# A graph layer on one core: gather table P in fp32 and built first, gathers that wait for P alone, six gather buffers, first bias in the silu

## The chip, the core and the metric

One core of one Trainium2 chip runs the whole program. The metric is device time in microseconds (us), the median of three runs. A profiled execution of the same program gives a trace; its engines are PE (TensorE matmuls, with PEld for its weight loads), DVE (VectorE), ACT (ScalarE), POOL (GpSimd) and SP (SyncE, which only issues transfers here).

## The reference, cut to what matters

The graph has 6250 nodes with 128 features and 100000 edges, sorted by `dst`. The part that the change touches is the first layer's message: for each edge, two rows of `x` and a radial function of the distance pass through a first linear map.

```python
radial = _gaussian_smearing(distances)
row, col = (edge_index[0], edge_index[1])
edge_features = jnp.concatenate([x[row], x[col], radial], axis=-1)
h = silu(edge_features @ Wm1 + bm1)
h = silu(h @ Wm2 + bm2)
messages = h @ Wm3 + bm3
out = jax.ops.segment_sum(messages, col, num_segments=x.shape[0])
...
u = silu(jnp.concatenate([x, out], axis=-1) @ Wu1 + bu1)
...
mean_src = jax.ops.segment_sum(edge_attr, src, num_segments=N) / cnt_src
```

Since `x[row] @ Wm1[0:128]` is row `row` of the table P = x Wm1[0:128], and likewise Q = x Wm1[128:256] for `col`, both tables are computed once and their rows are fetched per edge.

## The kernel before

**Prologue.** ACT's queue loads `x` in four pieces of 12 blocks (a block is 128 nodes, there are 49) and a last block. PE transposes the edge indices (line 518) and, when all of `x` is there (`lx`), the 49 blocks of `x` (line 526), which ACT copies to `xT`. After the range checks of the indices on DVE and the products of the small weights (lines 545 to 549), PE makes P and Q together, one 128x256 product per block (line 557), and adds the first bias `bm1` to the Q half with a bf16 product of ones (line 559). ACT copies Q to a staging tile and splits P into three bf16 parts together with DVE and POOL (lines 382 to 388, 393 and 502); the three parts together carry the fp32 value. SP writes both tables to memory, two blocks at a time (line 347). A row of `ptab` holds 3 x 128 bf16 values, 768 bytes. All five engines then pass `settled`, which waits for both tables and for all else that the prologue makes.

**First layer.** The edges come in 196 chunks of 512. A loop over ticks `t` runs on every engine, each with its own lag. For chunk `i`, POOL issues four gathers, `indirect_dma_start` of 128 rows of P each, at tick `i` (line 1046), into one of `NGP` = 4 buffers `gp`; it waits until PE has used the chunk that had the buffer (`h1p`). PE adds up in one bank, at tick `i + 3`, the product of Q's window and the radial part (`qw` and `rad`, line 1294), and the gathered rows, turned by products with an identity matrix: three bf16 products per 128 edges, 12 per chunk (line 1298). This raises `h1p`; ACT then applies the silu (line 1077). At tick `i + 5` comes the second product (line 1285), later the sums by `dst` (line 1258). Nodes whose edges are done are updated in pairs of blocks between the chunks.

**Second layer.** From tick 190 on, rows of `edge_attr` are loaded (8 buffers), multiplied on DVE, summed on ACT (line 939), and written by POOL with four scatters per chunk to tables in memory (line 928). The scatters stand behind all gathers in POOL's order: POOL issues 784 gathers and then 784 scatters. A last stage behind the last scatter ends the program.

Between engines there are only semaphores; the order on each engine is the written one. The gathers' wait and its place:

```python
def layer_pool(e):
    settled(e)
    for t in TICKS:
        i = chunk(t, 0)
        if i is not None:
            e.wait_ge(s["h1p"], i + 1 - NGP)
            for n in range(4):
                G.indirect_dma_start(...)      
    for i in range(RE):
        rows_pool(e, i)                        
```

Of the kernel before, what the change touches and what calls it, by code (L numbers as in the profile page):

```python
# [3 lines left out]
P = 128  # L4
NB = 49
NP = NB * P
ME = 512
# [10 lines left out]
NE, NGP, NOD, NST = 8, 4, 4, 8  # L18
# [101 lines left out]
def make_fills():  # L120

    out = []
    for g, (_, k, mn, mnl) in enumerate(GROUPS):
# [9 lines left out]
USED = {"z0": 2, "zx": 1, "z1": 1, "brow": 64, "cst": 16, "risrc": 48, "ridst": 48, "lx": 80, "ld": 224, "c0": 1, "c1": 5,  # L133
        "b3": 48, "r0": 13, "rt": 8, "r1": 8, "r2": 12, "xt": 13, "xtc": 13, "r3": 8, "bsr": 1, "relrow": 4, "rd": 96, "rb": 1,
        "rel": 2, "flag": 1, "c2": 5, "wt": 2, "c3": 1, "wready": 1, "pq": 25, "p1a": 25, "p1b": 25, "p2a": 25, "p2b": 12, "p3": 13,
# [17 lines left out]
class Region:  # L153
# [4 lines left out]
    def take(self, shape, dt, words):  # L158
# [12 lines left out]
PRO = ("z0", "zx", "z1", "brow", "cst", "risrc", "ridst", "lx", "ld", "c0", "c1", "b3", "r0", "rt", "r1", "r2", "xt", "xtc",  # L171
       "r3", "bsr", "relrow", "rd", "rb", "rel", "flag", "c2", "wt", "c3", "wready", "pq", "p1a", "p1b", "p2a", "p2b", "p3",
       "acc0", "lim") + tuple(f"pt{i}" for i in range(NST))
# [15 lines left out]
def gnn_kernel(nc, A, out):  # L189
# [10 lines left out]
    with ctx:  # L200
# [50 lines left out]
        bcol = sb("bcol", [P, 3])  # L251
        vbc = sb("vbc", [P, H])
        bias3 = sb("bias3", [P, 4, H], bf16)
# [16 lines left out]
        ptab, qtab = dr("ptab", [NP, 3 * H], bf16), dr("qtab", [NP, H])  # L270
# [13 lines left out]
        relrow, qrow, mrow = [take(ra, [2, ME], bf16) for _ in range(3)]  # L284
        mds0 = take(ra, [4, M])
        mn, mx, bs = take(ra, [2]), take(ra, [2]), take(ra, [2])
        bsr = take(ra, [2, P])
        lims, limok = take(ra, [2, M])[0:1], take(ra, [2, M])[0:1]
        ones1 = take(ra, [1])
        brow, bres, bpart = take(ra, [4, H])[0:1], take(ra, [2, 4 * H])[0:1], take(ra, [3, 4 * H], bf16)[0:1]  # L290
        stg = [take(ring, [2, 3 * H], bf16) for _ in range(NST)]
        stq = [take(ring, [2, H]) for _ in range(NST)]
        stf = [take(ring, [2, H]) for _ in range(NST)]
# [11 lines left out]
        def prologue_sp(e):  # L305
            for j, nm in enumerate(("bm1", "bm2", "bu1", "bi2")):
                SP.dma_start(brow[0:1, j, :], A["L0_gnn_" + nm].rearrange("(o f) -> o f", o=1)).then_inc(s["brow"], 16)
            e.wait_ge(s["z0"], 2)
# [4 lines left out]
            for dst, src in ((wm1a[:, :, :], A["L0_gnn_Wm1"][0:256, :].rearrange("(a p) f -> p a f", p=P)),  # L313
                             (wm3, A["L0_gnn_Wm3"]),
                             (wu1[:, :, :], A["L0_gnn_Wu1"].rearrange("(a p) f -> p a f", p=P)),
                             (wu2, A["L0_gnn_Wu2"]),
                             (wi1, A["L0_gnn_Wi1"])):
                SP.dma_start(dst, src).then_inc(s["ld"], 16)
            for j, nm in enumerate(("bm3", "bu2", "bi1")):
                SP.dma_start(bcol[:, j:j + 1], A["L0_gnn_" + nm].rearrange("(p o) -> p o", o=1)).then_inc(s["ld"], 16)  # L320
# [10 lines left out]
            for k in range(3):  # L331
                SP.dma_start(bias3[k:k + 1, :, :].rearrange("o a f -> o (a f)"), bpart[0:1, k, :]).then_inc(s["b3"], 16)
            e.wait_ge(s["relrow"], 2)
            for n, m0 in SPANS:
                SP.dma_start(reld[m0:m0 + n, :], relrow[0:n, m0 // P, :]).then_inc(s["rd"], 16)
            e.wait_ge(s["relrow"], 4)
# [3 lines left out]
            for q in range(25):  # L340
                nq = min(2, NB - 2 * q)
                if q % 2 == 0:
                    e.wait_ge(s["p3"], q // 2 + 1)
                else:
                    e.wait_ge(s["p2b"], (q + 1) // 2)
                for tb, sg in ((ptab, stg), (qtab, stq)):
                    SP.dma_start(tb[2 * q * P:(2 * q + nq) * P, :].rearrange("(i p) f -> p i f", p=P),
                                 sg[q % NST][:, 0:nq, :]).then_inc(s[f"pt{q % NST}"], 16)

        LD, RI, LX = 14 * 16, 3 * 16, 5 * 16  # L350
        PT = [32 * ((25 - i + NST - 1) // NST) for i in range(NST)]

        def tables_done(e):
            for i in range(NST):
                e.wait_ge(s[f"pt{i}"], PT[i])

        def sums_of(sg, nq):
            return sg[:, 0:nq].rearrange("p i (k f) -> p i k f", k=3)

        def halves_of(q, nq):  # L360

            return banks[1 + q % 4][:, 0:256 * nq].rearrange("p (i a f) -> p i a f", i=nq, a=2)

        def prologue_act(e):
            S.dma_start(cst[:, :], A["consts"][:, 0:NCST]).then_inc(s["cst"], 16)
            S.dma_start(lims.rearrange("o a m -> o (a m)"), A["consts"][0:1, NCST:NCST + 2 * M]).then_inc(s["lim"], 16)
            for b0 in range(0, FULL, 12):
                S.dma_start(x_sb[:, b0:b0 + 12, :], A["x"][b0 * P:(b0 + 12) * P, :].rearrange(
                    "(b p) f -> p b f", p=P)).then_inc(s["lx"], 16)
            e.wait_ge(s["zx"], 1)  # L370
            S.dma_start(x_sb[0:N - FULL * P, FULL, :], A["x"][FULL * P:N, :]).then_inc(s["lx"], 16)
            for q in range(13):
                nq = min(4, NB - 4 * q)
                e.wait_ge(s["xt"], q + 1)
# [1703 lines left out]
```

## Time and profile before

| what | us |
| --- | --- |
| runs (median, lowest, highest of 3) | 2219.43 (2217.99, 2221.95) |
| profiled execution, device time | 2222.41 |
| its span, first to last instruction | 2220.6 |
| busy in the span: PE, PEld | 1695.2, 1449.0 |
| busy in the span: DVE, ACT, POOL | 1637.6, 1278.6, 1517.3 |

The device time of the profiled execution is 1.8 us over its span, and 3.0 us over the median of the runs. Busy time is the time in which an engine had an instruction under way; instructions that only issue a transfer on SP or ACT, or that wait, are not in it.

### The profile page before, as it was taken

To read this page: it belongs to the slowest core of one execution; us is meant where nothing else is said; L and a number is where in the kernel's file an instruction comes from. 1 tells how busy PE (TensorE), PEld (TensorE's weight loads), DVE (VectorE), ACT (ScalarE), POOL (GpSimd) and SP (SyncE) were. 2 spreads that over 40 slices of the span, in tenths; PEclk is the share of its full clock that TensorE was granted. 3 is DMA by queue.
4 is the path that set the end of the run, shared out by engine and by line. 5 is a ranking of instruction groups with operands and counts; after the bars stand their busy time and mean duration, and the time that the engine had idled before them with its cause. 6 is when DMAs were issued, how large, how long until landed. Compare 5 with 4: busy or idle time off the path is not lost.

```text
span 2220.6 us, 45733 instructions
## 1 busy us (share of the span) xinstructions
PE 1695.2 (76%) x13152; PEld 1449.0 (65%) x13316; DVE 1637.6 (74%) x5020; ACT 1278.6 (58%) x3986; POOL 1517.3 (68%) x1585
## 2 busy tenths in 40 slices
PE   3587888888888888887774333999898998999740
PEld 3366766666766676666664333788788887888740
DVE  5587787788888888888764543588896665777677
ACT  1587777777877777997743533466673332333142
POOL 0467777777777777777677777777777777777500
PEclk8799999999999999999975555598998897989975
DMA  3668777787644445444463444789897888899712
GB/s 101 190 169 203 178 197 186 182 201 194 153 130 129 131 128 133 128 124 131 128 164 112 110 113 129 196 243 249 245 251 226 237 243 230 250 255 260 228 53 59
DMA packets 367314, 386.86 MB, mean 174 GB/s; under 512 B 68069, under 2 KB 297106, under 8 KB 367056
## 3 DMA queue, kind: packets, MB, share of 16 engines
q1 hardware_dynamic: 297874, 250.76, 43.6%
q0 software_dynamic: 62720, 129.76, 20.0%
q10 hardware_dynamic: 6462, 3.34, 0.6%
q8 instruction: 110, 1.80, 0.3%
q14 instruction: 148, 1.21, 0.2%
HBM read 288.93 MB, written 91.97 MB: 172 GB/s over the span
## 4 chain that ended last, share of the span: by engine, by line
POOL 31%; DVE 19%; PE 15%; issue 14%; DMA 12%; DVEq 3%; SPq 2%; ACT 2%; ACTq 1%; POOLq 0%
POOL ra L1046 17%; POOL gtab L928 14%; DMA rt<-bpar 4%; PE bank L1607 4%; DMA gtab<-ring,idx 3%; DVEq L746 3%; DMA ra<-ptab,gis 2%; PE bank L1001 2%; DVE ring L1158 2%; PE bank L1592 2%; DVE ring L1168 1%; PE bank L1584 1%; SPq L1399 1%; DVE ring L1173 1%; DVE bank L1182 1%
## 5 line engine op out<-in xcount | busy, mean ns | idle before, releaser
L1046 POOL DMA_INDIRECT ra<-ptab,gis x784 | 747.0, 953 | 263.4 <-issue 239.7
L928 POOL DMA_INDIRECT gtab<-ring,idx x784 | 761.6, 971 | 239.0 <-issue 226.8
L1001 PEld LDWEIGHTS bank<-ring 128*128 128x128 f32 x1568 | 262.6, 243 | 174.3 <-issue 128.9
L1001 PE MATMUL bank<-ring 128*128 128x78 f32 x1568 | 264.6, 326 | 136.4 <-DMA ring<-in_edge_attr 82.0
L1298 PEld LDWEIGHTS bank<-identb,ra 128*128 128x128 bf16 x2352 | 143.0, 99 | 233.4 <-DMA ra<-ptab,gis 178.9
L1298 PE MATMUL bank<-identb,ra 128*128 128x128 bf16 x2352 | 167.5, 222 | 95.9 <-DMA ra<-ptab,gis 95.3
L1258 PE MATMUL bank<-ring 128*128 128x78 f32 x1568 | 214.3, 281 | 14.7 <-DVE ring L1150 9.1
L1285 PE MATMUL bank<-wm,ring 128*128 128x128 f32 x1568 | 214.4, 281 | 5.8 <-issue 0.2
L1285 PEld LDWEIGHTS bank<-wm,ring 128*128 128x128 f32 x1568 | 214.0, 198 | 6.2
L1258 PEld LDWEIGHTS bank<-ring 128*128 128x128 f32 x1568 | 200.0, 198 | 21.0 <-DVE ra L1143 14.9
L1059 ACT ACTIVATE ring<-bank 128x512 f32<-128x512 f32 x196 | 116.2, 593 | 153.1 <-PE bank L1285 152.4
L945 ACT ACTIVATE ring<-ring 128x128 f32<-128x128 f32 x536 | 159.1, 299 | 78.3 <-DVE ring L977 77.8
L1607 PE MATMUL bank<-ring 128*128 128x130 f32 x1312 | 189.3, 298 | 17.3 <-DVE ra L1533 12.2
L1434 ACT ACTIVATE ring<-bank,attb 128x4 f32<-128x4 f32 x134 | 35.1, 262 | 258.4 <-PE bank L1594 257.9
L1607 PEld LDWEIGHTS bank<-ring 128*128 128x128 f32 x1312 | 170.1, 206 | 20.8 <-DVE ra L1533 14.6
L939 ACT ACTIVATE ring<-ring 128x206 f32<-128x206 f32 x248 | 89.6, 363 | 151.3 <-DVE ring L987 151.3
L1592 PE MATMUL bank<-cst,rt 128*128 128x1 f32 x1072 | 149.0, 260 | 13.6 <-ACT ring L945 13.3
L977 DVE TENSOR_TENSOR ring<-ring,bank 128x512 f32<-128x512 f32 x196 | 133.1, 679 | 33.5 <-DMA ring<-in_edge_attr 33.5
L1592 PEld LDWEIGHTS bank<-cst,rt 128*128 128x128 f32 x1072 | 145.3, 210 | 18.6 <-ACT ring L945 18.4
L1294 PE MATMUL bank<-ra,ring 128*128 128x512 f32 x264 | 142.9, 624 | 18.9 <-DVE ra L1217 18.7
L1499 DVE TENSOR_SCALAR rt<-rt,cst 128x512 bf16<-128x512 bf16 x134 | 50.5, 377 | 141.2 <-DMA rt<-bpar 141.1
L1584 PE MATMUL bank<-rt 128*128 128x512 bf16 x337 | 112.5, 438 | 39.9 <-DVE ring L974 22.7
(285 smaller groups left out, 3877.1 us busy)
## 6 DMA issues: line engine op xcount, KB each, us to landing
ring<-in_edge_attr SPq DMA_DIRECT2D x196, 256.0 KB, 4.8
ring<-gtab SPq DMA_DIRECT2D x89, 393.0 KB
gtab<-ring SPq DMA_DIRECT2D x36, 687.8 KB
ra<-in_edge_weight SPq DMA_DIRECT2D x132, 128.0 KB
rt<-srcm SPq DMA_DIRECT2D x134, 125.0 KB
ring<-gtab SPq DMA_DIRECT2D x49, 327.5 KB
ring<-reld SPq DMA_DIRECT2D x196, 78.0 KB
ring<-gtab SPq DMA_DIRECT2D x49, 262.0 KB
```

What stands on the lines that cost most here:

```text
L928: G.indirect_dma_start(out=gtab[group_of(i)][:, :], out_offset=bass.IndirectOffsetOnAxis(ap=idx[:, n, i:i + 1], axis=0), in_=row[i % NE][: ...
L945: k = S.activation(prod[i % NPR][:, n, 0:H], prod[i % NPR][:, n, 0:H], ACT.Identity, accum_out=lgs[i % 2][:, n:n + 1])
L977: k = V.tensor_tensor(v[:, :, 0:H], row[i % NE][:, :, 0:H], attp.rearrange("p (o f) -> p o f", o=1).to_broadcast([P, 4, H]), ALU.mult)
L1001: k = T.matmul(bk[:, 256:256 + W], row[i % NE][:, n, 0:H], od2[i % NO2][:, n, :], start=(first and n == 0), stop=(n == 3), skip_group_chec ...
L1046: G.indirect_dma_start(out=gp[i % NGP][:, n, :], out_offset=None, in_=ptab[:, :], in_offset=bass.IndirectOffsetOnAxis(ap=gis[:, n, i:i + 1 ...
L1258: k = T.matmul(small_bank(t)[:, 0:W], val[i % NVAL][:, n, :], ohd[i % NOD][:, n, :], start=(n == 0), stop=(n == 3), skip_group_check=True)
L1285: k = T.matmul(bk[:, n * P:(n + 1) * P], h1[i % 2][:, n * P:(n + 1) * P], wm2[:, :], start=False, stop=True, skip_group_check=True)
L1294: T.matmul(bk[:, :], qw[i % NQW], rad[i % NRD], start=True, stop=False, skip_group_check=True)
L1298: k = T.matmul(bk[:, n * P:(n + 1) * P], v[:, n, u * H:(u + 1) * H], identb[:, :], start=False, stop=(u == 2), skip_group_check=True)
L1584: k = T.matmul(banks[(1, 2)[i % 2]][:, :], w, lkr[i % NLK], start=(j == 0), stop=(j == 2), skip_group_check=True)
L1592: T.matmul(row_bank(i)[:, 384 + n:385 + n], lmk[i % NMK][:, n * P:(n + 1) * P], onec, start=False, stop=True, skip_group_check=True)
L1607: k = T.matmul(bk[:, j * (H + 2):(j + 1) * (H + 2)], coh1[(u - 4) % NCO][:, j * nk + n, :], ct[(u - 4) % NCT][:, j * nk + n, 0:H + 2], sta ...
```

## The change

1. The table P is one fp32 row of 128 values (512 bytes) in place of three bf16 parts. The splitting work on ACT, DVE and POOL goes.
2. The prologue is reordered: each piece of `x` has its own semaphore (`pt0` to `pt4`), the weights of P and Q (`wm1a`, `pt5`) are loaded before the edge indices, and PE makes four blocks of P right behind the transposes of those four blocks. The transposes of the `dst` indices stand in the middle of this. Q comes behind all of P, four blocks at a time, and then the products of the small weights. SP writes P (13 transfers), then the relative indices, then Q (13 transfers), then the two other index tables.
3. `layer_pool` waits for P (`tp`), the gather indices (`r2`) and the end of a few prologue steps whose memory the gather buffers take, in place of `settled`. The other engines keep `settled`.
4. `NGP` is 6.
5. `bm1` is a column that the first silu adds. The 49 products of line 559 go.
6. In the layer, 4 fp32 products with the fp32 identity take the place of the 12 bf16 products per chunk.

```diff
-NE, NGP, NOD, NST = 8, 4, 4, 8
+NE, NGP, NOD = 8, 6, 4
...
-        ptab, qtab = dr("ptab", [NP, 3 * H], bf16), dr("qtab", [NP, H])
+        ptab, qtab = dr("ptab", [NP, H]), dr("qtab", [NP, H])
...
+            for q in range(13):
+                nq = min(4, NB - 4 * q)
+                e.wait_ge(s["pv"], q + 1)
+                SP.dma_start(ptab[4 * q * P:(4 * q + nq) * P, :].rearrange("(i p) f -> p i f", p=P), stp[q][:, 0:nq, :]).then_inc(
+                    s["tp"], 16)
             e.wait_ge(s["relrow"], 2)
...
+            for j in range(4):
+                S.dma_start(x_sb[:, 12 * j:12 * j + 12, :], A["x"][12 * j * P:(12 * j + 12) * P, :].rearrange(
+                    "(b p) f -> p b f", p=P)).then_inc(s[f"pt{j}"], 16)
...
+            for t in range(14):
+                q = t
+                if q < 13:
+                    nq = min(4, NB - 4 * q)
+                    e.wait_ge(s["xt"], q + 1)
+                    S.copy(xT[:, 4 * q * P:(4 * q + nq) * P], banks[5 + q % 2][:, 0:nq * P]).then_inc(s["xtc"], 1)
+                q = t - 1
+                if q >= 0:
+                    nq = min(4, NB - 4 * q)
+                    e.wait_ge(s["pp"], q + 1)
+                    S.copy(stp[q][:, 0:nq, :].rearrange("p i f -> p (i f)"), banks[(0, 7)[q % 2]][:, 0:nq * P]).then_inc(s["pv"], 1)
...
         def layer_pool(e):
-            settled(e)
+            e.wait_ge(s["tp"], 13 * 16)
+            e.wait_ge(s["r2"], 3)
+            e.wait_ge(s["b3"], 48)
+            e.wait_ge(s["rb"], 1)
+            e.wait_ge(s["c1"], 5)
+            e.wait_ge(s["r3"], 5)
...
-                    S.activation(h1[i % 2], banks[(1, 5)[i % 2]][:, :], ACT.Silu).then_inc(s["h1"], 1)
+                    S.activation(h1[i % 2], banks[(1, 5)[i % 2]][:, :], ACT.Silu, bias=bcol[:, 3:4]).then_inc(s["h1"], 1)
...
-                        for u in range(3):
-                            k = T.matmul(bk[:, n * P:(n + 1) * P], v[:, n, u * H:(u + 1) * H], identb[:, :], start=False,
-                                         stop=(u == 2), skip_group_check=True)
+                        k = T.matmul(bk[:, n * P:(n + 1) * P], v[:, n, :], ident, start=False, stop=True, skip_group_check=True)
```

Three places show how the order moves. The first is PE's start of the prologue. Before, both sets of index transposes (L518) come first and the transposes of `x` (L526) wait for all of it (`lx`):

```order
L518 MATMUL bank<-cst,ra 128x128 [waits r0,cst]
L518 MATMUL bank<-cst,ra 128x128 x7
L518 MATMUL bank<-cst,ra 128x68 x8
L518 MATMUL bank<-cst,ra 128x128 [waits r1,r0]
...
L526 MATMUL bank<-cst,rx 128x128 [waits zx,lx]
L526 MATMUL bank<-cst,rx 128x128 x7
L526 MATMUL bank<-cst,rx 128x128 [waits xtc]
```

Now the transposes of `x` (L506) follow the first set of indices (L496), wait for one piece each (`pt0`, `pt1`), and alternate with the products of P (L515):

```order
L496 MATMUL bank<-cst,ra 128x68 x8
L506 MATMUL bank<-cst,rx 128x128 [waits zx,pt0]
L506 MATMUL bank<-cst,rx 128x128 x7
L515 MATMUL bank<-wm1a,rt 128x128 [waits xtc,pt5]
L515 MATMUL bank<-wm1a,rt 128x128 x3
L506 MATMUL bank<-cst,rx 128x128 x4
L515 MATMUL bank<-wm1a,rt 128x128 [waits xtc]
L515 MATMUL bank<-wm1a,rt 128x128 x3
L506 MATMUL bank<-cst,rx 128x128 [waits pt1]
```

P moved ahead of the second set of indices, of the base products and of Q, which is behind them now. The second place is POOL's first gathers. Before, they wait for all that `settled` names, and 16 calls are free of `h1p`:

```order
L393 TENSOR_TENSOR ring<-ring 128x2x128 [waits p1b] x12
L393 TENSOR_TENSOR ring<-ring 128x128 [waits p1b]
L1046 DMA ra<-ptab,gis 128x384 [waits xt,rd,pt0,b3,pt1,ld,pt2,z1,pt3,wready,pt4,c2,pt5,c0,pt6,flag,pt7,rel,r2]
L1046 DMA ra<-ptab,gis 128x384 x15
L1046 DMA ra<-ptab,gis 128x384 [waits h1p]
```

Now there is nothing ahead of them on POOL, and 24 calls are free of `h1p`:

```order
L2006 UNCONDITIONAL_BRANCH [waits barrier_Pool_Activation_PE_DVE_SP_gather]
L1038 DMA ra<-ptab,gis 128x128 [waits rb,c1,b3,r3,r2,tp]
L1038 DMA ra<-ptab,gis 128x128 x23
L1038 DMA ra<-ptab,gis 128x128 [waits h1p]
L1038 DMA ra<-ptab,gis 128x128 x3
```

The names `xt`, `rd`, `ld`, `wready`, `flag` and `rel` are gone from POOL's wait; PE and the others still wait for them. The third place is the end of SP's prologue, now:

```order
L338 DMA ptab<-ring 128x4x128 [waits pv] x12
L338 DMA ptab<-ring 128x128 [waits pv]
L342 DMA reld<-ra 128x512 [waits relrow]
L342 DMA reld<-ra 68x512
L346 DMA qtab<-ring 128x4x128 [waits qv] x12
L346 DMA qtab<-ring 128x128 [waits qv]
L350 DMA srcq<-ra 128x512 [waits relrow]
L351 DMA srcm<-ra 128x512
L350 DMA srcq<-ra 68x512
L351 DMA srcm<-ra 68x512
```

The four writes of the index tables stood ahead of both tables before; they are behind Q now, and `settled` waits for them (`rd`).

## Rows read from the trace of the kernel before

**Rows 1.** POOL's waits, whole span: us in total, times, longest us.
```profile
POOL gtab L928 <- issue: 226.8, 744, 0.3
```

**Rows 2.** POOL by line: duration ns min/median/max, first and last start us.
```profile
L1046 POOL DMA_INDIRECT ra<-ptab,gis x784: 940/946/1206, 90.9 to 1093.4; - x196
L928 POOL DMA_INDIRECT gtab<-ring,idx x784: 965/969/1156, 1094.6 to 2093.9; - x196
```

**Rows 3.** POOL's timeline, first gathers: start us, us, what, [idle before <-releaser].
```profile
117.79 0.94 POOL L1046 DMA_INDIRECT ra<-ptab,gis  x1 [6.91 <-PE bank L1298]
...
128.04 0.95 POOL L1046 DMA_INDIRECT ra<-ptab,gis  x1 [0.30 <-issue]
```

**Rows 4.** POOL's timeline, last gathers, with every long wait.
```profile
1041.73 0.94 POOL L1046 DMA_INDIRECT ra<-ptab,gis  x1 [3.82 <-PE bank L1298]
...
1072.90 0.94 POOL L1046 DMA_INDIRECT ra<-ptab,gis  x1 [1.36 <-PE bank L1298]
...
1079.81 0.95 POOL L1046 DMA_INDIRECT ra<-ptab,gis  x1 [2.21 <-PE bank L1298]
...
1089.61 0.95 POOL L1046 DMA_INDIRECT ra<-ptab,gis  x1 [5.09 <-PE bank L1298]
```

**Rows 5.** The chain that ended last, prologue: start us, us, what.
```profile
42.71 0.97 DVE rel L460
...
52.36 0.43 PE bank L546 x2
...
87.69 1.69 DMA qtab<-ring
```

**Rows 6.** PE's timeline, first chunk's gathered rows.
```profile
116.03 1.49 PE L1298 MATMUL bank<-identb,ra 128*128 128x128 bf16 x12
```

**Rows 7.** ACT's timeline in the prologue.
```profile
24.26 1.28 ACT L375 ACT_TABLE_LOAD   x1 [24.26 <-issue]
...
36.35 4.75 ACT L375 COPY rt<-bank 128x512 f32<-128x512 f32 x8 [0.27 <-PE bank L526]
```

**Rows 8.** PE's timeline in the prologue.
```profile
17.89 2.85 PE L518 MATMUL bank<-cst,ra 128*128 128x128 f32 x16 [17.89 <-DVE ra L429]
...
30.76 9.90 PE L526 MATMUL bank<-cst,rx 128*128 128x128 f32 x49 [1.64 <-DMA rx<-in_x]
```

**Rows 9.** PE's weight loads for the transposes of x (four per 512 columns).
```profile
30.76 1.57 PEld L526 LDWEIGHTS bank<-cst,rx 128*128 128x128 f32 x8 [1.84 <-DMA rx<-in_x]
...
37.67 0.42 PEld L526 LDWEIGHTS bank<-cst,rx 128*128 128x128 f32 x4 [0.26 <-ACT rt L375]
```

**Rows 10.** Windows: us, busy (count) of PE, PEld, DVE, ACT, POOL, granted PEclk, DMA, GB/s.
```profile
57.00:82.00 25.00, 24.95 (x138) 18.11 (x136) 12.99 (x33) 21.46 (x69) 7.39 (x11) 1.00 0.83 244
84.50:114.00 29.50, 1.80 (x18) 1.05 (x18) 17.41 (x65) 8.73 (x6) 15.43 (x16) 0.50 0.48 137
```

**Rows 11.** PE and PEld by line, 450 to 850 us: busy us, mean ns, idle before.
```profile
L1285 PE MATMUL bank<-wm,ring 128*128 128x128 f32 x640 | 84.2, 274 | 2.3
L1298 PE MATMUL bank<-identb,ra 128*128 128x128 bf16 x972 | 68.4, 220 | 43.6 <-DMA ra<-ptab,gis 43.2
...
L1285 PEld LDWEIGHTS bank<-wm,ring 128*128 128x128 f32 x640 | 83.7, 191 | 2.3
...
L1298 PEld LDWEIGHTS bank<-identb,ra 128*128 128x128 bf16 x972 | 57.2, 98 | 102.7 <-DMA ra<-ptab,gis 89.5 <-issue 13.1
```

**Rows 12.** ACT by line, 450 to 850 us, a function with a bias.
```profile
L1064 ACT ACTIVATE ra<-ra,cst 64x512 f32<-64x512 f32 x54 | 36.3, 711 | 3.0 <-DMA ra<-in_edge_weight 2.3
```

**Rows 13.** PE's timeline, starts of three chunks in a row after a late gather.
```profile
248.28 1.02 PE L1294 MATMUL bank<-ra,ring 128*128 128x512 f32 x2
...
255.67 1.02 PE L1294 MATMUL bank<-ring 128*128 128x512 f32 x2
```

**Rows 14.** Timelines of ACT and POOL: last row sum, first scatter, both of row chunk 8.
```profile
1121.60 0.19 ACT L939 ACTIVATION_READ_ACCUMULATOR ring<-ring 128x1 f32 x1
...
1135.61 0.97 POOL L928 DMA_INDIRECT gtab<-ring,idx  x1 [0.30 <-issue]
```

More of the change, by code:

```diff
@@ L350, in gnn_kernel @@
-        LD, RI, LX = 14 * 16, 3 * 16, 5 * 16
-        PT = [32 * ((25 - i + NST - 1) // NST) for i in range(NST)]
-        def tables_done(e):
[L354 to L362, printed above, removed]
+        LD, RI = 14 * 16, 3 * 16
+        PT = 16
@@ L390, in table_third @@
-        def table_third(eng, q):
-            nq = min(2, NB - 2 * q)
-            v = sums_of(stg[q % NST], nq)
-            return eng.tensor_tensor(v[:, :, 2, :], stf[q % NST][:, 0:nq, :], v[:, :, 1, :], ALU.subtract)
+                e.wait_ge(s["qp"], q + 1)
+                S.copy(stq[q][:, 0:nq, :].rearrange("p i f -> p (i f)"), banks[1 + q % 4][:, 0:nq * P]).then_inc(s["qv"], 1)
         def prologue_pool(e):
-            for q in range(0, 25, 2):
-                e.wait_ge(s["p1b"], q + 1)
-                table_third(G, q).then_inc(s["p3"], 1)
+            pass
@@ L539, in prologue_pe @@
             i.then_inc(s["rb"], 1)
+            e.wait_ge(s["r1"], 8)
+            for q in range(13):
+                e.wait_ge(s["qv"], q - 3)
+                for j in range(min(4, NB - 4 * q)):
+                    b = 4 * q + j
+                    i = T.matmul(banks[1 + q % 4][:, j * P:(j + 1) * P], xT[:, b * P:(b + 1) * P], wm1a[:, 1, :], start=(j == 0),
+                                 stop=True, skip_group_check=True)
+                i.then_inc(s["qp"], 1)
             e.wait_ge(s["ld"], LD)
+            e.wait_ge(s["pv"], 13)
             for j, w in enumerate((wm3, wu2)):
@@ L680, in gnn_kernel @@
         ra.off = NB * (H + 2) + FREE
-        gp = [take(ra, [4, 3 * H], bf16) for _ in range(NGP)]
+        gp = [take(ra, [4, H]) for _ in range(NGP)]
         rad = [take(ra, [ME]) for _ in range(4)]
@@ L1623, in gnn_kernel @@
         gwb, grad = [take(ring, [2, ME]) for _ in range(2)]
-        ggp, ggq = take(ring, [4, 3 * H], bf16), take(ring, [4, H])
+        ggp, ggq = [take(ring, [4, H]) for _ in range(2)]
         gh1 = take(ring, [ME])
@@ L1746, in general_act @@
                 e.wait_ge(g["h1p"], m + 1)
[L1747 removed]
+                S.activation(gh1[:, :], banks[1][:, :], ACT.Silu, bias=bcol[:, 3:4]).then_inc(g["h1"], 1)
                 e.wait_ge(g["h2p"], m + 1)
```

163 lines of the change are left out of this document (66 added, 97 removed).

## The prediction

> **What bounds the kernel now.** Read POOL first, by its waits and by its two lines. POOL issues 784 gathers and then 784 scatters. The gathers run from 90.9 to 1093.4 us and the scatters from 1094.6 to 2093.9 [rows 2]. Between scatters POOL never idles longer than 0.3 us, and the 0.3 us before nearly every call ends by "issue", that is by nothing that another engine does [rows 1]. So the two call rates are POOL's own. The call at 128.04 is the first of chunk 6 (call 24, counted from 0), the one at 1041.73 the first of chunk 187 (call 748), and 3.82 - 0.30 us of the stretch is a wait for PE [rows 3, 4]: (1041.73 - 3.52 - 128.04) / 724 = 1.257 us a gather, 5.03 us a chunk. A scatter takes (2093.9 - 1094.6) / 783 = 1.276 us.
>
> Then read where POOL does wait. Its timeline shows one wait of 6.91 us at 117.79, when the first four buffers are full and PE has not yet used chunk 0, and four at the end of the gathers, 3.82, 1.36, 2.21 and 5.09 us, when PE falls behind [rows 3, 4]. Less the usual 0.3 each, that is 6.6 and 11.3 us. The account closes: 90.9 + 784 x 1.257 + 17.9 = 1094.3. What follows the start of the last scatter is 2220.6 - 2093.9 = 126.7 us.
>
> Last, ask whether another engine is close to POOL's rate. Between 450 and 850 us PE sits idle 43.2 us in front of the gathered rows, over 80 chunks [rows 11]: 0.54 us a chunk. After one late gather PE starts a chunk at 248.28 and the next but one at 255.67 [rows 13]: when the data are there, the layer does a chunk in 3.70 us, against POOL's 5.03. POOL sets the pace, and the time is the start of chunk 6's gather, plus what POOL waits later, plus fixed calls and tail.
>
> **When the tables are ready.** Before, all of x is awaited until 30.76, its transposes end at 40.66, and the base products release DVE at 42.71 [rows 8, 5]; P and Q come last and the last write of Q lands at 87.69 + 1.69 = 89.4 [rows 5]. That opens `settled`.
>
> Now PE starts with the src transposes, 17.9 to 20.7 [rows 8], and two groups of four x transposes (0.79 each while slow, from 1.57 for eight [rows 9]). The first P waits for the first copy of `xT`, and ACT is free only after its table load, 25.54 [rows 7]; a copy is 0.59 (4.75 for eight [rows 7]), so P begins near 26.2. A group of four P products costs 4 x 0.43 = 1.72 at the low clock (one fp32 product of 128 columns, two passes [rows 5]) and 1.05 at the high one (84.2 us for 80 groups of line 1285 [rows 11]). With its transposes (0.42 fast [rows 9]) a step is 2.5 or 1.47 us. ACT's two copies, 1.2 us, fit inside. The x transposes before were slow from 30.76 and fast by 37.67 (four loads go from 0.79 to 0.42 [rows 9]); I take 5.5 us for this, so P's steps to 31.7 are slow. Two slow steps, the rest of a third, two fast ones, the dst transposes at about 1.5 (half of 2.85), six fast steps and the short last block come to 47.3 us. The copy, an issue of 0.45 and a landing of 1.7 [rows 5] bring P to memory near 50, and the first gather, 1.5 us behind the landing as before (89.4 to 90.9), to about **52**.
>
> Behind P come the base products (2.0 us, from 40.66 to 42.71), Q (twelve groups of 1.05 and one block: 12.9) to 62.2, copy and write (1.1), four index writes of about 0.45 behind it on SP, and a landing of 1.7: `settled` opens near **67**, 22.4 us earlier than 89.4. The products of the small weights behind Q (four of 0.43 and a few DVE copies) end no later. The dst transposes in the middle of P delay DVE's index work, but that waits for the base products in any case (42.71 [rows 5], now near 49); its end is off the path as long as it takes less than the 13 us of Q.
>
> **The gathers.** Chunk 0's rows are through PE at 116.03 + 1.49 = 117.5, 28.1 us after `settled` [rows 6]. Nothing in that stretch changes (DVE's preparation, the distances, ACT's zeroing, the radial part), except four fp32 products for twelve bf16: +0.2 while slow. So now 67 + 28.3 = 95.3. The early gathers run from 52 to 52 + 24 x 1.257 = 82.2; POOL then waits 13 us. That wait is the old 6.6 us one grown, and it hides any error of the gathers' start below 13 us. Chunk 6 starts at 95.6 instead of 128.04: **32.4 us** earlier, of which 22.4 is `settled` and 10.1 the two more buffers (two chunks).
>
> The late waits: with six buffers chunk 187 needs what chunk 185 needed before. Carrying the starts forward without the four waits, chunk 195 would start at 1078.3 on the old scale, needing chunk 189, which PE ends near 1073. All four waits go: **11.3 us**.
>
> **What it costs.** PE: 1.05 - 68.4 / 81 = +0.21 us a chunk [rows 11], under the 0.54 of waiting; if that cover were gone it would be 196 x 0.21 = 41 us. The bias in the silu: no row has that form. A pass of 512 columns takes 0.594 us without a bias [rows 7] and 0.711 in the function with one [rows 12], so from nothing to 0.12 us a chunk; ACT is busy 58% of the span and waits for PE behind each chunk, which hides either. Removed on ACT, DVE and POOL: the splits, already counted by the new prologue. A gather call of 512 bytes of fp32 is not in the trace: between 0.946 (768 bytes) and 0.969 (a scatter of 524 bytes) [rows 2], so from 0 to 784 x 0.023 = 18 us; a smaller row giving a shorter call has no row for it, the smaller scatter being the longer one. I take 0, since it is the same operation and direction. The scatters start 11 us earlier against the layer: for chunk 8 the row sum is ready at 1121.79 and the scatter starts at 1135.61, 13.8 us of slack [rows 14], the least of the first sixty; 11.3 and some 3 us of slower PE use it up, so I set 2 us, between 0 and 5.
>
> **Sum.** First scatter 95.6 + 190 x 5.03 + 2 = 1053.3, before 1094.6: 41.3 us earlier. Profiled 2222.4 - 41.3 = 2181; that execution was 3.0 above the median, so **2178 us** against 2219.43. A difference within 0.2% (4.4 us) is about what a measurement here can't tell from none.
>
> **Rivals.**
> *A slow clock through the prologue.* After 84.5 the granted clock is 0.50 (the 1.2 GHz level) while PE mostly waits; when it works on without a pause it is 1.00 (2.4 GHz) [rows 10]. If PE's short waits for ACT and for pieces of x hold it low all through, P ends near 26.2 + 12 x 2.5 + 2.9 = 59, Q takes 22 us, and `settled` gains 2 us or so in place of 22: about 21 us less, 2199. For it: the work begins cold. Against it: P's steps follow each other without a gap once ACT copies. The Trainium skill, "TensorE: Matmul & The Clock Gate", section "What's actually happening", says that the throttled clock is the default and activity releases it. By that rule the rise comes at some point of this loop; the rows show one rise from the loads' times [rows 9] and one level of 1.00 in steady work [rows 10].
>
> *The late waits stay as waits for row sums.* If the last ticks of the layer, not the buffers, set the end of that stage, the 11.3 us come back: 2189.
>
> *Dearer gathers.* The upper bound above, 18 us less: 2196.
>
> *PE becomes the bound: slower.* If the fp32 rows' weight loads do not run beside the products, a chunk pays 8 x (0.191 + 0.131) = 2.58 us for 0.84 now, +1.7, less 0.54: 1.2 x 196 = 235 us, and the gain gone from +0.75 a chunk on. Against it: line 1285 has this very form, and its 84 us of loads lie beside 84 us of products [rows 11]. The same page, section "Weight-path perf modes", says that fast weight load is off for fp32. A bf16 load here takes 98 ns and an fp32 one 191, so by that rule loads alone go from 1.18 to 1.53 us a chunk, +0.35, still under 0.54.
>
> *No change.* POOL's head start becomes waiting because the layer keeps its own pace near 5.03: 2219. The 3.70 us a chunk [rows 13] and PE's waits for the gathered rows [rows 11] speak against it.
>
> **Chances.** Forecast 0.62, own range 2166 to 2190; slow clock 0.13; row sums 0.10; dearer gathers 0.07; slower 0.04; no change 0.04. The range, 2164 to 2201, holds the first four but for the worst of the slow clock. All these four are faster by over 0.2%: 0.92; same 0.04; slower 0.04.
>
> **What would show it.** First gather near 52; `settled` near 67; one wait of some 13 us before call 24, near 95; then none over 1 us up to the first scatter near 1053; gather calls still at 0.946; 4 products of line 1285's cost per chunk. It is wrong if P waits for something other than PE (the pieces of x), if the clock stays low, or if POOL waits inside the layer.

## The result, and the profile after

The changed kernel takes **2169.04 us** (median of 8 runs, 2166.35 to 2170.56), the kernel before 2219.57 (8 runs beside them, 2217.99 to 2221.95): a ratio of 0.9771, 95% interval 0.9761 to 0.9782. It is 50.5 us faster; the forecast was 2178, range 2164 to 2201. The profiled execution took 2171.94 us for a span of 2169.9, at a mean granted clock of 0.87.

The span is 50.7 us shorter than before. POOL's two lines, by duration (ns min/median/max) and first and last start, say where, beside [rows 2]:

```profile
L1038 POOL DMA_INDIRECT ra<-ptab,gis x784: 940/944/1894, 50.9 to 1052.5; - x196
L915 POOL DMA_INDIRECT gtab<-ring,idx x784: 954/958/1093, 1053.7 to 2044.4; - x196
```

The first scatter starts 1094.62 - 1053.74 = 40.9 us earlier (forecast 41.3). The scatters then run at (2044.37 - 1053.74) / 783 = 1.265 us in place of 1.276, which is 8.7 us more that no term of the forecast held: a call's median went from 969 to 958 ns. The tail behind the start of the last scatter is 125.5 us, 1.1 us less than before. 40.9 + 8.7 + 1.1 = 50.7.

POOL's timeline (start, us, what, [idle before <-releaser]), at the places of [rows 3, 4]:

```profile
50.89 1.89 POOL L1038 DMA_INDIRECT ra<-ptab,gis  x1 [50.44 <-DMA ptab<-ring]
...
81.61 0.94 POOL L1038 DMA_INDIRECT ra<-ptab,gis  x1 [0.30 <-issue]
95.61 0.94 POOL L1038 DMA_INDIRECT ra<-ptab,gis  x1 [13.05 <-PE bank L1289]
...
1052.50 0.94 POOL L1038 DMA_INDIRECT ra<-ptab,gis  x1 [0.30 <-issue]
1053.74 0.98 POOL L915 DMA_INDIRECT gtab<-ring,idx  x1 [0.30 <-issue]
```

Twenty-four early calls, one wait of 13.05 us, call 24 at 95.61, and then no wait over 0.3 us to the first scatter. POOL's waits over the whole span (us in total, times, longest) leave nothing else beside the usual 0.3 us of a call [rows 1]; the ten waits for PE are the long one and nine of 0.3 us:

```profile
POOL gtab L915 <- issue: 221.7, 727, 0.3
POOL ra L1038 <- DMA ptab<-ring: 50.4, 1, 50.4
POOL ra L1038 <- PE bank L1289: 15.8, 10, 13.1
```

The prologue, all engines on one timeline (SPq is the issue of a DMA by SyncE), to be set against [rows 5, 6]:

```profile
27.32 2.05 PE L515 MATMUL bank<-wm1a,rt 128*128 128x128 f32 x8 [3.81 <-ACT rt L373]
...
35.68 1.06 PE L515 MATMUL bank<-wm1a,rt 128*128 128x128 f32 x8
...
46.03 1.39 PE L515 MATMUL bank<-wm1a,rt 128*128 128x128 f32 x10
...
48.54 11.21 PE L535 MATMUL bank<-wm1a,rt 128*128 128x128 f32 x98
...
63.63 0.38 SPq L351 DMA_DIRECT2D srcm<-ra  x1
...
68.23 0.29 DVE L1087 COPY bank<-cst 128x128 f32<-128x128 f32 x1 [5.91 <-DMA srcm<-ra]
...
93.66 1.68 PE L1289 MATMUL bank<-cst,ra 128*128 128x128 f32 x8
```

P is built from 27.3 to 47.4, Q to 59.75, `settled` opens at 68.1, and chunk 0's rows are through PE at 95.33. The granted clock in P's loop, by windows (us, then busy time of PE, PEld, DVE, ACT, POOL, granted clock, DMA share, GB/s):

```profile
27.00:33.50 6.50, 6.18 (x29) 6.21 (x30) 0.32 (x1) 3.00 (x6) 0.00 (x0) 0.50 0.18 49
34.00:47.50 13.50, 13.50 (x126) 13.42 (x124) 8.53 (x24) 9.82 (x19) 0.00 (x0) 1.00 0.59 166
```

Low (1.2 GHz) to about 33.5, then full (2.4 GHz). From 450 to 850 us, the fp32 rows and the silu with its bias (busy us, mean ns, idle before), beside [rows 11, 12]:

```profile
L1289 PE MATMUL bank<-cst,ra 128*128 128x128 f32 x648 | 89.4, 281 | 28.8 <-DMA ra<-ptab,gis 28.6
...
L1289 PEld LDWEIGHTS bank<-cst,ra 128*128 128x128 f32 x648 | 81.5, 191 | 81.4 <-DMA ra<-ptab,gis 66.6 <-issue 14.5
L1069 ACT ACTIVATE ring<-bank,bcol 128x512 f32<-128x512 f32 x80 | 55.0, 688 | 13.7 <-PE bank L1289 12.6
```

And row chunk 8, last row sum and first scatter, on ACT's and POOL's timelines, beside [rows 14]: the lead fell from 13.8 to 1094.29 - 1090.63 = 3.7 us, and was not used up.

```profile
1090.44 0.19 ACT L926 ACTIVATION_READ_ACCUMULATOR ring<-ring 128x1 f32 x1
...
1094.29 0.96 POOL L915 DMA_INDIRECT gtab<-ring,idx  x1 [0.30 <-ACT ring L926]
```

### The profile page after: what moved, and what is told of

The parts are those of the page before. It is cut to its first block, busy times and chain, and to the rows that moved or that the text cites. A ratio compares the mean times of both kernels' runs of the same rounds, so it can differ in the third digit from the quotient of the medians.

```text
span 2169.9 us, 44116 instructions
## 1 busy us (share of the span) xinstructions
PE 1716.6 (79%) x12418; PEld 1493.5 (69%) x12581; DVE 1619.1 (75%) x4983; ACT 1279.9 (59%) x3937; POOL 1504.2 (69%) x1572
## 4 chain that ended last, share of the span: by engine, by line
DVE 28%; POOL 23%; issue 12%; PE 11%; DMA 11%; DVEq 6%; SPq 3%; ACT 2%; POOLq 0%; ACTq 0%
POOL gtab L915 12%; POOL ra L1038 12%; DVEq L733 5%; DMA gtab<-ring,idx 4%; DMA rt<-bpar 4%; PE bank L1597 4%; DVE ring L1150 3%; DVE ring L1160 3%; DVE ring L1165 2%; PE bank L988 2%; DVE bank L1174 2%; DVE ring L1171 2%; DVE ring L1155 2%; PE bank L1582 2%; DVE ring L1152 1%
## 5 line engine op out<-in xcount | busy, mean ns | idle before, releaser
L915 POOL DMA_INDIRECT gtab<-ring,idx x784 | 752.8, 960 | 239.1 <-issue 221.7
L988 PE MATMUL bank<-ring 128*128 128x78 f32 x1568 | 264.7, 326 | 120.6 <-DMA ring<-in_edge_attr 73.1
L1289 PEld LDWEIGHTS bank<-cst,ra 128*128 128x128 f32 x1568 | 203.0, 193 | 147.9 <-DMA ra<-ptab,gis 83.2
L1289 PE MATMUL bank<-cst,ra 128*128 128x128 f32 x1568 | 213.2, 279 | 34.5 <-DMA ra<-ptab,gis 34.1
L1250 PE MATMUL bank<-ring 128*128 128x78 f32 x1568 | 205.6, 275 | 22.4 <-DVE ring L1142 16.0
L1277 PEld LDWEIGHTS bank<-wm,ring 128*128 128x128 f32 x1568 | 209.2, 194 | 5.8
L1069 ACT ACTIVATE ring<-bank,bcol 128x512 f32<-128x512 f32 x196 | 134.8, 688 | 29.0 <-PE bank L1289 26.2
```

The lines of the kernel that those rows point to most:

```text
L915: G.indirect_dma_start(out=gtab[group_of(i)][:, :], out_offset=bass.IndirectOffsetOnAxis(ap=idx[:, n, i:i + 1], axis=0), in_=row[i % NE][: ...
L988: k = T.matmul(bk[:, 256:256 + W], row[i % NE][:, n, 0:H], od2[i % NO2][:, n, :], start=(first and n == 0), stop=(n == 3), skip_group_chec ...
L1069: S.activation(h1[i % 2], banks[(1, 5)[i % 2]][:, :], ACT.Silu, bias=bcol[:, 3:4]).then_inc(s["h1"], 1)
L1250: k = T.matmul(small_bank(t)[:, 0:W], val[i % NVAL][:, n, :], ohd[i % NOD][:, n, :], start=(n == 0), stop=(n == 3), skip_group_check=True)
L1277: k = T.matmul(bk[:, n * P:(n + 1) * P], h1[i % 2][:, n * P:(n + 1) * P], wm2[:, :], start=False, stop=True, skip_group_check=True)
L1289: k = T.matmul(bk[:, n * P:(n + 1) * P], v[:, n, :], ident, start=False, stop=True, skip_group_check=True)
```

## The experiments

Two questions were open: whether the 40.9 us came by the terms of the sum, and where the other 8.7 came from. All ratios are to the kernel before, run on the same chip. In the table, call 0 is POOL's first gather, call 24 the first gather of chunk 6 and the first scatter marks the end of the gathers, each by its start in us in the profiled execution; the last column is the median of the 784 scatter calls.

| run | us, median | ratio (95%) | call 0 | call 24 | first scatter | scatter, ns |
|---|---|---|---|---|---|---|
| changed kernel | 2169.04 | 0.9771 (0.9761 to 0.9782) | 50.89 | 95.61 | 1053.74 | 958 |
| four buffers | 2191.12 | 0.9868 (0.9853 to 0.9883) | 49.88 | 104.64 | 1071.99 | 958 |
| gathers after `settled` | 2170.18 | 0.9776 (0.9763 to 0.9790) | 64.89 | 95.13 | 1051.59 | 958 |
| tiles moved back | 2169.31 | 0.9770 (0.9755 to 0.9785) | 50.77 | 95.42 | 1050.87 | 958 |
| tables moved back | 2168.00 | 0.9764 (0.9749 to 0.9779) | 49.95 | 94.98 | 1050.30 | 958 |
| zero before the loop | 2168.20 | 0.9752 (0.9737 to 0.9767) | 50.29 | 90.25 | 1045.35 | 958 |
| early layer | 2156.36 | 0.9714 (0.9700 to 0.9728) | 50.43 | 82.82 | 1038.10 | 958 |
| rows used twice | 2190.17 | 0.9859 (0.9844 to 0.9874) | 50.20 | 97.37 | 1066.55 | 958 |
| wide rows, four buffers | 2199.45 | 0.9901 (0.9886 to 0.9916) | 54.73 | 109.91 | 1078.25 | 958 |
| scatter's surroundings | 2177.08 | 0.9806 (0.9791 to 0.9821) | 50.42 | 94.82 | 1051.39 | 969 |
| POOL operations | 2177.96 | 0.9807 (0.9791 to 0.9823) | 50.37 | 96.01 | 1049.47 | 969 |
| semaphore number | 2169.28 | 0.9769 (0.9753 to 0.9786) | 49.32 | 94.29 | 1049.09 | 958 |
| early table | 2151.18 | 0.9692 (0.9679 to 0.9705) | 43.60 | 75.09 | 1031.73 | 958 |

**Four buffers.** The buffer terms of the sum, undone.

```diff
-NE, NGP, NOD = 8, 6, 4
+NE, NGP, NOD = 8, 4, 4
```

> The changed kernel with four gather buffers instead of six; nothing else differs. Theory A (the sum's two buffer terms are right): POOL now stops before call 16, where chunk 4 needs chunk 0's buffer, and resumes at about 95.6 us, so call 24 comes at 95.6 + 8 x 1.257 = 105.7 instead of 95.6; at the end chunk 195 must wait for chunk 191, which PE finishes at 1061.8 in the changed kernel and 10.1 later here, so the last gathers start near 1072 and the first scatter comes near 1077 instead of 1053.7: 23 us more, about 2192. Rival B (only the start counts, the late waits have gone for another reason): first scatter near 1063.8, about 2179. Rival C (the buffers do nothing, the earlier tables gave it all): about 2169.

Measured 2191.12, 22 us more than the changed kernel, as theory A had it (2192). POOL's timeline has both ends of it:

```profile
94.65 0.94 POOL L1038 DMA_INDIRECT ra<-ptab,gis  x1 [23.25 <-PE bank L1289]
...
1019.45 1.05 POOL L1038 DMA_INDIRECT ra<-ptab,gis  x1 [5.62 <-PE bank L1289]
...
1050.44 0.94 POOL L1038 DMA_INDIRECT ra<-ptab,gis  x1 [1.16 <-PE bank L1289]
...
1057.24 0.94 POOL L1038 DMA_INDIRECT ra<-ptab,gis  x1 [2.07 <-PE bank L1289]
...
1067.00 0.94 POOL L1038 DMA_INDIRECT ra<-ptab,gis  x1 [4.98 <-PE bank L1289]
```

The early stop comes eight calls sooner and call 24 is at 104.64, 9 us later; and four late waits are back, 12.6 us in all above the usual 0.3 each. They answer one by one to the kernel before's [rows 4]. Taken out of the changed kernel, the two buffers are worth 22 of its 50 us.

**Gathers after `settled`.** The early start of the gathers, undone.

```diff
         def layer_pool(e):
-            e.wait_ge(s["tp"], 13 * 16)
...
-            e.wait_ge(s["r3"], 5)
+            settled(e)
```

> The changed kernel in which POOL waits, as before the change, for everything that the settled function names, not for P alone; six buffers stay. Theory A (the wait before call 24 hides most of the gathers' start): settled opens at 68.1, first gather near 69, 24 calls of 1.257 end near 99.3, so call 24 starts near 99.3 instead of 95.6: 3.7 us more, about 2173. Rival B (the early start is worth what it is earlier): the first gather moves by 18 us and so does the end, about 2187. Rival C: nothing, 2169, if chunk 0 in PE is what opens call 24 in both.

Measured 2170.18, ratio 0.9776 against 0.9771: no difference that these runs can tell. That is rival C's number, but not for its reason: call 24 does not wait here, and the 24 calls themselves set it, as in theory A. The price of 3.7 us in theory A did not come. POOL's and DVE's timelines show why: `settled` itself opened at 64.0, 4 us earlier than in the changed kernel.

```profile
64.15 0.29 DVE L1082 COPY bank<-cst 128x128 f32<-128x128 f32 x1 [3.80 <-DMA srcm<-ra]
...
64.89 1.11 POOL L1033 DMA_INDIRECT ra<-ptab,gis  x1 [64.44 <-issue]
...
95.13 0.94 POOL L1033 DMA_INDIRECT ra<-ptab,gis  x1 [0.30 <-issue]
```

Half of that is P's loop, which ended at 45.45 in this execution; it ended between 45.9 and 47.5 in the other runs that leave the loop alone, and nothing in this edit touches it, so this half is taken as chance. The other half goes with the gathers: from the end of Q's products to `settled` it took 6.2 us here, and 7.4 to 8.6 in the twelve profiled runs with gathers in flight. In eleven of these about one us more is spent up to the end of SyncE's issues, and in all of them the last index write lands later behind its issue (3.4 to 4.2 us, against 2.9 here). The part of the change that lets the gathers start ahead of `settled` brings nothing that these runs can tell as long as chunk 0 is late: it turns into the wait before call 24, and, by this one execution without it, holds up the transfers that end that wait.

**Zero before the loop.** If chunk 0's way opens call 24, any shortening of it must show there.

```diff
         def layer_act(e):
             settled(e)
+            S.copy(acch..., zerof...)
+            S.copy(acce[:, 0:FREE]..., zerof...).then_inc(s["zacch"], 1)
             for t in TICKS:
...
-                if t == 0:
-                    S.copy(acch..., zerof...)
-                    S.copy(acce[:, 0:FREE]..., zerof...).then_inc(s["zacch"], 1)
```

> The changed kernel with one thing moved: ScalarE sets the two accumulators to zero (5.42 and 0.93 us) right after settled, while it waits for its first data, instead of between the first square (82.96) and the first exponential (90.59). Theory A (what opens call 24 is chunk 0's way through the layer, not the gathers): the exponential ends near 85.5, DVE reaches the first one-hot at 86.2 instead of 91.25, chunk 0 is through PE near 90.3 and call 24 starts near 90.5 instead of 95.6: 5.1 us less, about 2164. Rival B (POOL's start decides, or the layer gives the time back at the row sums, whose least lead is 3.7 us): no change, about 2169.

```profile
90.25 0.94 POOL L1038 DMA_INDIRECT ra<-ptab,gis  x1 [8.10 <-PE bank L1288]
```

Call 24 came at 90.25, as theory A had it. The time did not follow in full: 2168.2, five runs from 2163.04 to 2169.04, against 2164 of theory A and 2169 of rival B. In the profiled one (2168.4) five scatters waited 3.9 us in all beyond the usual 0.3 each, waits that the changed kernel does not have (longest 0.3 there). Most of it is in this line, where 42 x 0.3 are usual:

```profile
POOL gtab L915 <- ACT ring L1423: 16.1, 42, 1.8
```

These are row chunks whose attention weight comes late from ACT, between 1581 and 2016 us. Why this kernel meets them and the next one, earlier still, does not, stays open.

**Early layer.** All that stands between `settled` and chunk 0 and needs nothing late, moved ahead of it or into later ticks. The words in brackets stand for code that is left out here.

```diff
         def layer_act(e):
+            e.wait_ge(s["relrow"], 4)
+            e.wait_ge(s["wready"], 1)
+            (both zeroings)
             settled(e)
...
         def layer_dve(e):
-            settled(e)
+            e.wait_ge(s["tp"], 13 * 16)
             (preparation of the counts)
+            settled(e)
             for t in TICKS:
+                (pattern at t == 3 and 4, rows of the scatters at 10 <= t < 18)
...
         def layer_sp(e):
-            e.wait_ge(s["pat"], 1)   # now ahead of the first fill that uses it
```

> The changed kernel with all that stands between settled and chunk 0 and needs no late table done before settled opens: the two accumulators set to zero behind the small weights, DVE's preparation of the counts behind P's table, the rows of the scatters and their pattern set in later ticks, and SyncE's first loads no longer behind that pattern. Theory A (as for the run before): chunk 0 is through PE before the 24 early calls end (50.9 + 24 x 1.257 = 81.1 to 82.9), the wait of 13 us before call 24 goes, everything after it comes 12.7 us earlier, about 2156. Rival B (the row sums at the transition, least lead 3.7 us, bind): about 2165, with a wait before a scatter of the first 20 row chunks. Rival C (DVE's moved fills delay the layer, gathers wait for buffers again): 2160 to 2169.

Measured 2156.36 against 2156 of theory A. PE is through with chunk 0 at 79.27, ahead of call 24, which does not wait any more:

```profile
77.35 1.92 PE L1299 MATMUL bank<-cst,ra 128*128 128x128 f32 x8
```

```profile
82.82 0.94 POOL L1042 DMA_INDIRECT ra<-ptab,gis  x1 [0.30 <-issue]
```

So the wait of 13 us was on the path to the end, and what it waited for was chunk 0. The row sums did not bind: no scatter waits longer than the usual 0.3 us.

**Rows used twice.** How much cover PE has. The kernel leaves the right sum out: every gathered row is added twice, and only the time is of interest.

```diff
-                        k = T.matmul(..., v[:, n, :], ident, start=False, stop=True, ...)
+                        for u in range(2):
+                            k = T.matmul(..., v[:, n, :], ident, start=False, stop=(u == 1), ...)
```

> The changed kernel in which PE takes every gathered row twice (eight fp32 products a chunk instead of four, so P counts twice in the output): 1.05 us a chunk of extra work. It asks how much cover PE has. Theory A (the layer does a chunk in some 3.9 us where the data are there, as chunks 1 to 5 of the changed kernel show, so 1.1 us are free at POOL's 5.03): the steady part keeps its rate; only the last 20 chunks, where PE is behind already, take about 20 us more, of which the buffers pass on some 15: about 2185. Rival B (the idle time in front of the gathered rows, 0.54 us a chunk before, less 0.21, is all the cover): 0.72 us a chunk more over 190 chunks, about 2306.

Measured 2190.17, near theory A's 2185 and far from 2306. From 450 to 850 us PE is busy throughout, and POOL still issues as many gathers as in the changed kernel, 319 (first the window, then POOL's line in it):

```profile
450.00:850.00 400.00, 396.71 (x3384) 357.48 (x3424) 325.68 (x1122) 302.19 (x413) 303.07 (x319) 1.00 0.47 119
```

```profile
L1038 POOL DMA_INDIRECT ra<-ptab,gis x319 | 303.2, 951 | 97.2 <-issue 95.4 <-PE bank L1290 1.8
```

1.05 us a chunk is therefore hidden in the steady part, but for the 1.8 us of that line; the 21 us come from waits of the last gathers (13 us), of scatters (6) and before call 24 (2).

**Wide rows, four buffers.** The price of a gather by its bytes.

```diff
-ptab = dr("ptab", [NP, H])
+ptab = dr("ptab", [NP, 3 * H // 2])      # the last third zeros, written early
...
-gp = [take(ra, [4, H]) for _ in range(NGP)]
+gp = [take(ra, [4, 3 * H // 2]) for _ in range(NGP)]
```

> The run with four buffers, with rows of P of 768 bytes (512 used, 256 of zeros behind them): as many bytes in a gather as in the kernel before. Theory A (a gather's price is per call, not per byte): gather median still 944 ns, first scatter within 3 us of 1072.0, scatters 958 ns, about 2191. Rival B (the size of the gathered rows sets the price): gather median 946 or more, and scatters back at 969 ns if the queue that both share is what carries the size over: 8.6 us more, about 2200.

Neither in full. The gather's median is 946 ns, that of the kernel before, for rows of 768 bytes, and 944 for 512 in the run with four buffers; the scatters stay at 958. So theory A is right on the scatters and wrong on the first scatter's time, and rival B is right on the gather alone. Of the 8.3 us against that run, about 5 stand in the prologue, where the zeros' own write is added: call 0 comes 4.9 us later and call 24 5.3. Another 3.2, in the profiled execution, are waits of three scatters for ACT.

```profile
L1040 POOL DMA_INDIRECT ra<-ptab,gis x784: 941/946/2074, 54.7 to 1077.0; - x196
```

So 256 bytes a row cost 2 ns a call, 1.6 us in all 784. The Trainium skill, "Perfetto Trace Analysis", section "DMA Instruction — SWDGE (GPSIMD)", says that such a call's span in the profile ends when the last descriptor is written, not when the data have moved. The trace agrees: the span grows by 2 ns of 944 for half as many bytes again.

**Five runs on the scatter's 11 ns.** Nothing in the scatter was edited. Two runs put back, one each, the places that the change had shifted.

```diff
+        gap = sb("gap", [P, 63])
         ring = region("ring", 17408)
```

> The changed kernel with 252 unused bytes of each partition ahead of the ring of tiles, so that the scattered rows (and all else in that ring) lie at the on-chip addresses of the kernel before. In the changed kernel a scatter call takes 958 ns in the median, before 969, though nothing in the call was edited. Theory A (the place of the source tile sets it): scatters back at 969 ns, the time 784 x 0.011 = 8.6 us longer, about 2177.6. Rival B (the place of the table in device memory): 958 ns and about 2169. Rival C (neither; something else in the program): 958 ns here and in the next run too.

```diff
-        ptab = dr("ptab", [NP, H])
+        ptab = dr("ptab", [NP + NP // 2, H])[0:NP, :]
```

> The changed kernel with P's table allocated half as large again, as many bytes as the kernel before had, of which the first part is used: every table behind it lies at the device memory address that it had before. Theory A of the run before (the on-chip place of the source): scatters at 958 ns, about 2169. Rival B (the place of the scattered table): scatters at 969 ns, the time 8.6 us longer, about 2177.6. Rival C: 958 ns in both runs.

Both theories fell, and rival C, 958 ns in both, is what came. The third run put four things back at once: both places, the number of the semaphores that the scatters raise, and 13 tensor operations on POOL.

```diff
         def prologue_pool(e):
-            pass
+            for q in range(13):
+                G.tensor_tensor(gapb[:, q, :], zerof[:, 0:8], onesb[:, 0:8], ALU.subtract)
...
+ROWS = (("spare",) + ...          # one semaphore ahead of the scatters' own
+(both places as in the two runs before)
```

> A second try at the 11 ns by which a scatter call became shorter. The changed kernel with four things of the kernel before brought back together: 252 bytes ahead of the ring of tiles, the tables at their former places in device memory, the semaphores of the scatters with their former numbers, and 13 tensor operations on POOL in the prologue (of 8 columns, on unused tiles; the kernel before had 13 of 256 there, the changed kernel has none). Theory A (POOL's own earlier operations, the numbers, or places that matter only together): scatter median 969 ns, about 8.6 us more, 2177. Rival B (none of the four): 958 ns, about 2169, and the cause stays open among what else changed, such as the gathers' bf16 rows.

969 ns and 2177.08. Two more runs took it apart.

```diff
+            for q in range(13):
+                G.tensor_tensor(gapb[:, q, :], zerof[:, 0:8], onesb[:, 0:8], ALU.subtract)
```

> Of the four things of the run before last, the 13 tensor operations on POOL in the prologue alone; the kernel is otherwise the changed one. The places alone had left 958 ns each. Theory A (POOL's own earlier tensor operations lengthen each of its later scatters): scatter median 969 ns, about 8.6 us more, 2177. Rival B (the number of the semaphore that a scatter counts up): 958 ns, about 2169, and the next run shows 969. Rival C (places in both memories matter only together, or with one of these): 958 ns in both runs.

```diff
+ROWS = (("spare",) + ...
```

> The changed kernel with one unused semaphore declared ahead of those of the scatters, so that each has the number it had in the kernel before (one higher than in the changed kernel); nothing else. Theory A of the run before (POOL's operations): 958 ns, about 2169. Rival B (the number): scatter median 969 ns, about 2177. Rival C: 958 ns in both.

The scatter's line (ns min/median/max) in the five, in the order tiles, tables, all four, POOL's operations alone, the semaphore alone:

```profile
L916 POOL DMA_INDIRECT gtab<-ring,idx x784: 954/958/1082, 1050.9 to 2040.9; - x196
```

```profile
L915 POOL DMA_INDIRECT gtab<-ring,idx x784: 954/958/1080, 1050.3 to 2040.8; - x196
```

```profile
L920 POOL DMA_INDIRECT gtab<-ring,idx x784: 965/969/1092, 1051.4 to 2050.1; - x196
```

```profile
L919 POOL DMA_INDIRECT gtab<-ring,idx x784: 965/969/1105, 1049.5 to 2049.4; - x196
```

```profile
L915 POOL DMA_INDIRECT gtab<-ring,idx x784: 954/958/1108, 1049.1 to 2039.2; - x196
```

The operations themselves stand at the start of POOL's timeline, here in the run with them alone:

```profile
3.58 2.13 POOL L389 TENSOR_TENSOR gapb<-rx,onesb 128x8 bf16<-128x8 f32 x13 [3.12 <-DVE bt L397]
```

Thirteen small tensor operations on POOL, 2.1 us of work at 3.6 us, make each of 784 scatters a thousand microseconds later 11 ns longer: 2177.96 against 2169.28 with the semaphore alone, 8.7 us. The kernel before had 13 such operations, of up to 256 columns in place of 8, to split P; the change took all of them off POOL.

**Early table.** With the wait gone, POOL's first gather is the path. This is the kernel of the early layer with P begun earlier.

```diff
             for j in range(4):
                 S.dma_start(x_sb[:, 12 * j:12 * j + 12, :], ...)
+                if j == 1:
+                    S.copy(spare[:, :], zerof[:, 0:1])
...
-            S.dma_start(lims, ...)      # now issued by SyncE, behind bias3
```

> The kernel of the run on the early layer, with P begun earlier as well: ScalarE's table load is brought ahead of its last two issues of x by a copy of one column, and the small load of limits, whose issue held ScalarE from 22.22 to 25.27, is issued by SyncE. Theory A (with the wait before call 24 gone, POOL's start is the whole path): ScalarE can copy the first transposes at 22.6 instead of 26.59, P and the first gather come up to 3.9 us earlier, near 47, and the end as much, about 2153. Rival B (the pieces of x or the slow clock hold P): less than 1 us, about 2156. Rival C (chunk 0 comes late again for POOL, whose margin was 82.8 - 79.3 = 3.5 us): a wait before call 24, 2154 to 2156.

2151.18, and the first gather 6.8 us earlier than in the early layer, where 3.9 were expected. PE's timeline and the window of the same stretch give the rest:

```profile
21.61 1.91 PE L513 MATMUL bank<-cst,rx 128*128 128x128 f32 x8
23.44 1.15 PE L522 MATMUL bank<-wm1a,rt 128*128 128x128 f32 x8
```

```profile
23.40:30.00 6.60, 6.60 (x60) 6.59 (x60) 2.59 (x4) 4.93 (x10) 0.00 (x0) 1.00 0.56 165
```

In the changed kernel PE paused 3.81 us for ACT ahead of the first P, and its clock was at 0.50 from there to about 33.5; here it goes on without a pause and the clock is 1.00 from the first P on. P begins 3.9 us earlier than in the changed kernel, and its loop takes 17.2 us in place of 20.1. What released the first gather last is not P's write any more, but DVE's work on the indices (line 462), which ends at 43.5; an earlier landing of P alone would not bring the gathers forward any more:

```profile
43.60 1.50 POOL L1046 DMA_INDIRECT ra<-ptab,gis  x1 [43.15 <-DVE ring L462]
```

By the ratios this version is some 18 us faster than the changed kernel, and it is 68 us faster than the one before.

## Why the prediction was right, and where it was not

**P and the first gather.** P from 26.2 to 47.3 was 27.3 to 47.4 measured; a step took 2.56 us slow (2.5 forecast) and 1.33 fast (1.47 forecast). The first gather came at 50.9 for 52. The 24 early calls then took 1.34 us each from start to start in place of 1.257, so that they ended at 82.5 all the same (82.2 forecast).

**`settled`.** 68.1 for 67, by two errors that nearly cancel: Q's products took 11.2 us, not 12.9, but the last index write landed 4.1 us behind its issue, where the sum put 1.7 from a write without gathers in flight. The run with the gathers after `settled` puts their share at 2 us of its opening.

**Chunk 0 and call 24.** 28.3 us were set between `settled` and the end of chunk 0's rows; 27.2 were measured. Call 24 was forecast at 95.6 and came at 95.61, after a wait of 13 us. The mechanism is as forecast, but a match that close is luck: `settled` came 1.1 us late and chunk 0 took 1.1 us less. The 10.1 for two buffers stands by the run with four, where call 24 came 9.0 later.

**The late waits.** All four gone, as forecast, and back with four buffers. The least lead of the row sums was 3.7 us, so the 2 us set for them were nothing in this execution. By luck they were made up by gathers of 1.2607 us (1.257 forecast: 2.8 us more over 760 calls); nine other runs with six buffers had 1.2545 to 1.2587. Slower gathers also leave the row sums more time: in the run with POOL's operations alone, whose gathers took 1.2545, the first scatter of row chunk 8 waited 1.2 us beyond the usual for its row sum. So the term is real, and lies between 0 and 1.2 us in these two.

```profile
1091.55 0.97 POOL L919 DMA_INDIRECT gtab<-ring,idx  x1 [1.47 <-ACT ring L930]
```

**Gather price, bias, PE.** The gather is 944 ns, 2 under the row of before, and by the wide rows that is the bytes. The silu takes 688 ns with its bias and took 597 without in the same stretch of the kernel before (means of 80), 91 ns more and so inside 0 to 0.12 us; it stayed hidden. The Trainium skill, "ScalarE: Activation LUTs", section "What ACT_TABLE_LOAD costs", gives about 93 ns for a pointer operand. The trace agrees with 91. The line of before is:

```profile
L1077 ACT ACTIVATE ring<-bank 128x512 f32<-128x512 f32 x80 | 47.8, 597 | 12.5 <-PE bank L1298 11.4
```

PE's 0.21 us a chunk rose by 89.4 / 81 - 68.4 / 81 = 0.26 and stayed hidden, but the cover was mis-sized: 0.54 us is what PE idles in front of the gathered rows, not what it can spare. Rows used twice hid 1.05 more on top, so the gain would not have been gone "from +0.75 a chunk on". The two chunks in 3.70 us each [rows 13] were the better row: they leave 1.33 us of POOL's 5.03, and the 0.26 and 1.05 together are 1.31.

**The step that missed.** "Removed on ACT, DVE and POOL: the splits, already counted by the new prologue": of POOL's 13 operations the sum counted only their place in the prologue. Whether the program has them also sets the price of the scatters, 8.7 us by the scatters' starts (784 x 0.011 = 8.6 by the medians), the largest part of the 9 by which the forecast was too high. No row of before could show it, but a scatter priced 23 ns above a gather, with fewer bytes, was the place at which it could have been asked.

**The rivals.** The clock was slow for 6 us of P's loop only, not through the prologue. POOL's head start did become waiting, as in the rival of no change, but only the 13 us that the sum held; the layer kept up with the gathers behind it. The late waits did not become waits for row sums, gathers did not become dearer, and the fp32 weight loads lie beside their products (81.5 us of loads beside 89.4).

## What to carry to other kernels

Where one engine paces a program, ask of each thing made earlier whether that engine can use it: the early gathers only became a wait for chunk 0, while work cleared from chunk 0's way was worth all of its 13 us. Size cover by how fast the stage runs when its data are there, not by one engine's idle time in front of one operand. And when work leaves the pacing engine altogether, look at its other calls again; they may change price.

## What the hardware showed that was not expected

A scatter call takes 958 ns where POOL runs no tensor operation in the program (four fills of constants at its start aside) and 969 where it runs 13 of 8 columns a thousand microseconds earlier; gathers keep their 944 in both. Whether running them counts or only having them in POOL's program, and how many it takes, was not tried; why it happens stays open.

With gathers in flight the last small write of the prologue landed 3.4 to 4.2 us behind its issue (twelve runs), and 2.9 without (one run); the issues ahead of it took about 1 us more in eleven of the twelve.

A pause of 3.8 us on PE ahead of P cost more than the pause: the granted clock was 0.50 for the 6 us behind it, against 1.00 without the pause, and the first gather gained 6.8 us where 3.9 had been the pause's worth.
